# Five of the eight groups' x1 turned in 32x32 blocks by VectorE and moved through DRAM, in place of TensorE transposes

### What does this kernel compute?

```python
q, k, v = (split_heads(x @ w + b) for w, b in ((wq, bq), (wk, bk), (wv, bv)))
attn = softmax(q @ k.T * scaling + adj[:, None])      # 128 graphs, 8 heads, 128 x 128
x1 = rmsnorm(x + merge_heads(attn @ v) @ wo + bo, alpha1, gamma1)     # 128 x 384 for a graph
ff = silu(x1 @ w1 + b1) @ w2 + b2                      # 384 -> 1536 -> 384
out = layernorm(x + rmsnorm(x1 + ff, alpha2, gamma2))
```

### Which lines change?

For groups 1 to 5 (slots 3 to 7) TensorE's transposes of x1 are left out. VectorE instead transposes x1 in 32x32 blocks into `x1_blocks`, after the third `hidden_lo` of the slot. The sync engine stores them to DRAM in one transfer (384 KB) and, when that has landed, loads them in four transfers (96 KB each) into `x1T_raw`, so that block (i, q) comes to the place of block (q, i). The five transfers are issued behind `move_blocks` of the same slot. ScalarE makes x1T_hi and VectorE x1T_lo from `x1T_raw` in SBUF, in two pieces each, at the same places in their programs as before. Groups 0, 6 and 7 stay as they were. `scores` no longer waits for x1T_lo where PSUM isn't used for x1. Some semaphores of the norms are merged (`x1_scaled`, `y_scaled`, `stats_ready`: one for both graphs in place of two), with the same waits.

```diff
@@ -128,6 +128,8 @@
         probs = sb("probs", [P, PAIR, HEADS * P])
         ctxT = [sb(n, [P, PAIR, kd, P], F32R) for n in ("ctxT_hi", "ctxT_lo")]
         x1 = sb("x1", [P, 2, PAIR, d])
+        x1_blocks = sb("x1_blocks", [P, QUARTERS, PAIR, kd, TILE])
+        x1T_raw = sb("x1T_raw", [P, QUARTERS, PAIR, kd, TILE])
         x1T = [sb(n, [P, kd, toks], F32R) for n in ("x1T_hi", "x1T_lo")]
         h_raw, h = split_sb("h", H_RING, 2 * toks)
 
...
@@ -244,6 +248,14 @@
 
 
             return g < 2
+
+        def x1_by_dma(g):
+
+
+            return 1 <= g <= groups - 3
+
+        def x1_by_pe_through(g):
+            return 1 + sum(not x1_by_dma(before) for before in range(g))
 
         def slot_contexts(g):
 
...
@@ -309,6 +321,8 @@
                 slot(t)
 
         probs_dram = nc.dram_tensor("probs_blocks", (PAIR, P, QUARTERS, HEADS * TILE), F32, kind="Internal").ap()
+
+        x1_dram = nc.dram_tensor("x1_blocks_dram", (P, QUARTERS, PAIR * kd * TILE), F32, kind="Internal").ap()
 
         block = ctx.enter_context(nc.Block())
 
...
@@ -385,6 +399,20 @@
                         sp.dma_start(probs[j * TILE:(j + 1) * TILE, b].rearrange("p (i c) -> p i c", i=QUARTERS),
                                      probs_dram[b, :, j].rearrange("(i r) c -> r i c", r=TILE)).then_inc(
                                          blocks_loaded[b], 16)
+
+            def move_x1(g):
+
+                sp.wait_ge(x1_blocks_ready, g)
+                if g > 1:
+
+                    sp.wait_ge(x1T_loaded, 16 * QUARTERS * (g - 1))
+                    sp.wait_ge(x1T_lo, through(g - 1))
+                sp.dma_start(x1_dram, x1_blocks[:].rearrange("p q b c r -> p q (b c r)")).then_inc(
+                    x1_blocks_stored, 16)
+                sp.wait_ge(x1_blocks_stored, 16 * g)
+                for q in range(QUARTERS):
+                    sp.dma_start(x1T_raw[q * TILE:(q + 1) * TILE].rearrange("p i b c r -> p i (b c r)"),
+                                 x1_dram[:, q].rearrange("(i r) w -> r i w", r=TILE)).then_inc(x1T_loaded, 16)
 
             def store_y(g):
                 if g < last:
...
@@ -439,6 +467,8 @@
                     store_y(g_out)
                 if live(g_scores) and not blocks_by_pe(g_scores):
                     move_blocks(g_scores)
+                if x1_by_dma(t - LAG_ATTN):
+                    move_x1(t - LAG_ATTN)
                 if t == groups:
 
                     store_y(g_out)
...
@@ -522,7 +552,10 @@
                 if live(g_ff):
 
                     pool.wait_ge(h_lo[lo_first(t)], through(g_ff))
-                    pool.wait_ge(x1T_done, through(g_ff))
+                    if x1_by_dma(g_ff):
+                        pool.wait_ge(x1_blocks_ready, g_ff)
+                    else:
+                        pool.wait_ge(x1T_done, x1_by_pe_through(g_ff))
                     pool.tensor_tensor(x1[:, g_ff % 2], x1[:, g_ff % 2], row(B2),
                                        ALU.add).then_inc(x1_b2_ready, 1)
                 if t >= 2 and live(t + 1):
...
@@ -614,7 +647,7 @@
                     pe.wait_ge(probsT_ready[b], through(g - 1))
                 elif live(g - 1):
                     pe.wait_ge(scores_biased[b], through(g - 1))
-                if b == 0 and live(g + LAG_SCORES - LAG_FF):
+                if b == 0 and live(g + LAG_SCORES - LAG_FF) and not x1_by_dma(g + LAG_SCORES - LAG_FF):
                     pe.wait_ge(x1T_lo, through(g + LAG_SCORES - LAG_FF))
                 if g == 0 and b == 1:
                     for other in range(PAIR):
...
@@ -771,7 +804,7 @@
                 for m in range(steps - lag, together):
                     for b in range(PAIR):
                         down(g, m, b)
-                if live(g + LAG_FF - LAG_ATTN):
+                if live(g + LAG_FF - LAG_ATTN) and not x1_by_dma(g + LAG_FF - LAG_ATTN):
                     transpose_x1(g + LAG_FF - LAG_ATTN)
 
                 for b in range(PAIR):
...
@@ -850,7 +883,16 @@
                 act.activation(x1T[HI][:], xT_early[:], ACT.Copy).then_inc(early_hi, 1)
 
             def transposed_x1_hi(g):
-                act.wait_ge(x1T_done, through(g))
+                if x1_by_dma(g):
+                    act.wait_ge(x1T_loaded, 16 * QUARTERS * g)
+
+                    act.wait_ge(up_done[steps - 1], through(g - 1))
+                    for b in range(PAIR):
+                        e = act.activation(x1T[HI][:, :, b * P:(b + 1) * P].rearrange("p c (i r) -> p c i r", r=TILE),
+                                           x1T_raw[:, :, b].rearrange("p i c r -> p c i r"), ACT.Copy)
+                    e.then_inc(x1T_hi, 1)
+                    return
+                act.wait_ge(x1T_done, x1_by_pe_through(g))
                 act.activation(x1T[HI][:].rearrange("p c n -> p (c n)"), ps_att[0][:, 0:kd * toks],
                                ACT.Copy).then_inc(x1T_hi, 1)
 
...
@@ -1055,8 +1097,26 @@
                 dve.wait_ge(early_hi, 1)
                 dve.tensor_tensor(x1T[LO][:], xT_early[:], x1T[HI][:].bitcast(F32), ALU.subtract).then_inc(early_lo, 1)
 
+            def transpose_x1(g):
+                if g > 1:
+
+                    dve.wait_ge(x1_blocks_stored, 16 * (g - 1))
+                for b in range(PAIR):
+                    dve.wait_ge(x1_ready[b], through(g))
+                    e = dve.transpose(x1_blocks[:, :, b].rearrange("p q c r -> p c q r"), x1[:, g % 2, b, :])
+                e.then_inc(x1_blocks_ready, 1)
+
             def transposed_x1_lo(g):
                 dve.wait_ge(x1T_hi, through(g))
+                if x1_by_dma(g):
+                    for b in range(PAIR):
+                        e = dve.tensor_tensor(
+                            x1T[LO][:, :, b * P:(b + 1) * P].rearrange("p c (i r) -> p c i r", r=TILE),
+                            x1T_raw[:, :, b].rearrange("p i c r -> p c i r"),
+                            x1T[HI][:, :, b * P:(b + 1) * P].rearrange("p c (i r) -> p c i r", r=TILE).bitcast(F32),
+                            ALU.subtract)
+                    e.then_inc(x1T_lo, 1)
+                    return
                 dve.tensor_tensor(x1T[LO][:].rearrange("p c n -> p (c n)"), ps_att[0][:, 0:kd * toks],
                                   x1T[HI][:].rearrange("p c n -> p (c n)").bitcast(F32),
                                   ALU.subtract).then_inc(x1T_lo, 1)
...
@@ -1294,6 +1354,8 @@
                                 norm1(g_attn, 1)
                             if live(g_out) and g_out < last:
                                 layer_norm(g_out, 1)
+                        if m == 2 and x1_by_dma(g_attn):
+                            transpose_x1(g_attn)
                 if live(g_attn) and t > 2:
                     transposed_x1_lo(g_attn)
                 if t == 2:
...
```

More of the change, by code:

```diff
@@ L198, in build_layer @@
         rms1_ready = sems("rms1_ready", PAIR)
-        x1_scaled = sems("x1_scaled", PAIR)
+        x1_scaled = sem("x1_scaled")
         x1_ready = sems("x1_ready", PAIR)
@@ L202, in build_layer @@
         x1T_done, x1T_hi, x1T_lo = sem("x1T_done"), sem("x1T_hi"), sem("x1T_lo")
+        x1_blocks_ready, x1_blocks_stored, x1T_loaded = (
+            sem("x1_blocks_ready"), sem("x1_blocks_stored"), sem("x1T_loaded"))
         up_done = sems("up_done", steps)
@@ L215, in build_layer @@
         rms2_ready = sems("rms2_ready", PAIR)
-        y_scaled = sems("y_scaled", PAIR)
+        y_scaled = sem("y_scaled")
         y_summed = sems("y_summed", PAIR)
-        stats_ready = sems("stats_ready", PAIR)
+        stats_ready = sem("stats_ready")
         var_ready = sems("var_ready", PAIR)
@@ L1146, in norm1 @@
                                          scalar=inv_rms1[:, b:b + 1], in1=rows[:, ALPHA1, :],
-                                         op0=ALU.mult, op1=ALU.mult).then_inc(x1_scaled[b], 1)
-                dve.wait_ge(x1_scaled[b], through(g))
+                                         op0=ALU.mult, op1=ALU.mult).then_inc(x1_scaled, 1)
+                dve.wait_ge(x1_scaled, through(g, PAIR) - 1 + b)
                 dve.tensor_tensor(x1[:, g % 2, b, :], x1[:, g % 2, b, :], rows[:, GAMMA1, :],
@@ L1169, in last_alpha2 @@
                 dve.tensor_tensor(x1[:, last % 2, b, :], y[:, b, :], rows[:, ALPHA2, :],
-                                  ALU.mult).then_inc(y_scaled[b], 1)
+                                  ALU.mult).then_inc(y_scaled, 1)
             def norm2_and_stats(g, b):
@@ L1176, in norm2_and_stats @@
                                              in1=rows[:, ALPHA2, :], op0=ALU.mult,
-                                             op1=ALU.mult).then_inc(y_scaled[b], 1)
-                dve.wait_ge(y_scaled[b], through(g))
+                                             op1=ALU.mult).then_inc(y_scaled, 1)
+                dve.wait_ge(y_scaled, through(g, PAIR) - 1 + b)
                 if b == 0:
@@ L1187, in norm2_and_stats @@
                 dve.wait_ge(y_summed[b], through(g))
```

(4 more changed lines are left out.)

### Where does the old version spend its time?

The page is one execution under the profiler, slowest core; times in us unless marked ns, Lnnn a source line. Parts: engine busy times, 40 slices in busy tenths (PEclk is TensorE's granted clock), DMA queues, the critical chain, the costliest instruction groups (busy, mean ns, idle before and its releaser), DMA issues.

```text
span 375.2 us, 7912 instructions; the slowest of 8 cores (373.2 to 375.2 us)
## 1 busy us (share of the span) xinstructions
PE 361.5 (96%) x3151; PEld 352.1 (94%) x3151; DVE 251.4 (67%) x437; ACT 210.0 (56%) x576; POOL 122.9 (33%) x139
## 2 busy tenths in 40 slices
PE   7899989999999999999999999999999999999992
PEld 4899888999999999999999999999999999999991
DVE  2759888594389725986279833898459983765725
ACT  3647786973458544773529534585347922833620
POOL 1010735732513144301623116135121352432502
PEclk9999999999999999999999999999999999999997
DMA  6768648337104380254503454041631460110201
GB/s 166 236 167 241 152 86 282 100 74 213 26 16 105 101 224 9 59 107 174 114 2 98 87 180 88 16 104 24 200 69 42 154 157 2 45 42 2 84 2 42
DMA packets 27093, 38.34 MB, mean 102 GB/s; under 512 B 2864, under 2 KB 23472, under 8 KB 27056
## 3 DMA queue, kind: packets, MB, share of 16 engines
q1 hardware_dynamic: 27056, 37.83, 37.7%
HBM read 25.24 MB, written 9.44 MB: 92 GB/s over the span
## 4 chain that ended last, share of the span: by engine, by line
PE 89%; DVE 3%; ACT 3%; DMA 2%; SPq 1%; issue 0%; POOL 0%; POOLq 0%; ACTq 0%
PE ps_work L551 29%; PE ps_rows L754 27%; PE ps_att L551 9%; PE ps_rows L551 7%; PE ps_rows L700 6%; PE ps_att L641 5%; DMA wv_s_raw<-in_wv 2%; PE ps_work L604 2%; PE ps_work L608 2%; PE ps_att L586 1%; ACT probs L870 1%; SPq L403 1%; PE ps_att L700 1%; DVE neg_max L1079 1%; DVE probs L1074 1%; PE ps_att L572 1%
## 5 line engine op out<-in xcount | busy, mean ns | idle before, releaser
L1154 DVE TENSOR_TENSOR h_lo<-h_raw,h_hi 128x512 fp32r<-128x512 f32 x48 | 37.1, 783 | 53.9 <-ACT h_hi L928 53.9
L754 PE MATMUL ps_rows<-w_s_hi,h_lo 128*128 128x384 f32 x192 | 65.3, 340 | 0.0
L754 PE MATMUL ps_rows<-w_s_hi,h_hi 128*128 128x384 f32 x192 | 64.6, 337 | 0.0
L754 PE MATMUL ps_rows<-w_s_lo,h_hi 128*128 128x384 f32 x192 | 64.5, 336 | 0.0
L551 PE MATMUL ps_work<-x1T_hi,w_s_lo 128*128 128x256 f32 x228 | 64.4, 283 | 0.0
L551 PE MATMUL ps_work<-x1T_lo,w_s_hi 128*128 128x256 f32 x228 | 64.4, 283 | 0.0
L551 PE MATMUL ps_work<-x1T_hi,w_s_hi 128*128 128x256 f32 x228 | 64.0, 281 | 0.0
L923 ACT ACTIVATE h_raw<-ps_work,cols_s 128x256 f32<-128x256 f32 x76 | 31.8, 470 | 54.0 <-PE ps_work L551 51.6
L870 ACT ACTIVATE probs<-probs,neg_max 128x128 f32<-128x128 f32 x128 | 49.6, 392 | 19.8 <-DVE neg_max L1079 19.6
L551 PEld LDWEIGHTS ps_work<-x1T_hi,w_s_hi 128*128 128x128 f32 x228 | 43.3, 190 | 0.0
L551 PEld LDWEIGHTS ps_work<-x1T_lo,w_s_hi 128*128 128x128 f32 x228 | 42.8, 188 | 0.0
(11 more groups left out here) (181 smaller groups left out, 935.4 us busy)
## 6 DMA issues: line engine op xcount, KB each, us to landing
probs_blocks<-probs SPq DMA_DIRECT2D x12, 512.0 KB, 3.8
probs<-probs_blocks SPq DMA_DIRECT2D x48, 128.0 KB, 4.5
w_s_raw<-in_w SPq DMA_DIRECT2D x6, 768.0 KB, 10.7
x_in<-in_x SPq DMA_DIRECT2D x8, 384.0 KB, 3.4
x_last<-in_x SPq DMA_DIRECT2D x8, 384.0 KB, 3.2
xT_raw<-in_xT SPq DMA_DIRECT2D x7, 384.0 KB, 3.9
qk_last<-qk_flat SPq DMA_DIRECT2D x42, 64.0 KB, 2.4
out<-y SPq DMA_DIRECT2D x7, 384.0 KB, 2.7
```

The lines of the kernel that those rows point to most:

```text
L754: mm = pe.matmul(ps_rows[b][:, 0:d], h[sta][:, m % H_RING, at:at + P], w2_s[mov][:, 2 * m + j], start=(m == 0 and j == 0 and i == 0), stop ...
L1154: dve.tensor_tensor(h[LO][:, m % H_RING], h_raw[:, m % H_RING], h[HI][:, m % H_RING].bitcast(F32), ALU.subtract).then_inc(h_lo[m], 1)
```

### What were the times without the change?

| | before |
|---|---|
| median of 3 runs | 378.49 us |
| the profiled execution, time | 376.94 us |
| its span, slowest core (all: 373.2 to 375.2) | 375.2 us |
| TensorE busy | 361.5 us, 96% |
| VectorE busy | 251.4 us, 67% |
| ScalarE busy | 210.0 us, 56% |
| GpSimd busy | 122.9 us, 33% |
| granted TensorE clock, mean | 0.994 |
| DMA | 38.34 MB, q1 37.7% of 16 engines |
| TensorE on the chain that ended last | 89% |

### What was predicted before the run?

The prediction took TensorE (96% busy) to bound the kernel. Output_product starting about 3.8 us later in five slots, the transposes' saving already inside that, adds 19 us: 397 us, range 385 to 406.

### Faster or slower?

New time over old: 1.1185, so slower.

The change made the kernel slower: 425.88 us (median of six executions, 420.59 to 436.43) against 386.44 us for the kernel before in its six (377.86 to 397.25). The ratio is 1.1185, interval 1.1136 to 1.1234. The prediction was 397 us, 385 to 406: the right direction, but less than half of the loss.

A forecast was written before the change was run, and what follows sets the result against it.

The forecast's parts named there:

- the price of a slot: At output_product in each of five slots: it starts about 3.8 us later than before the change, 19 us in all.
- What the transposes are worth: On TensorE's chain of waits: six transposes fewer save 0.66 us a slot, 3.3 us in five; VectorE's transposes cost nothing.
- The chain and its slack: Late loads hold x1T_hi, then x1T_lo, residual2 and ctxT_lo before output_product; at most half a microsecond of slack.
- When the loads land: In the queue: probabilities' loads handed out until 181.11, store of x1 landed at 184.5, its four loads at 189 to 190.
- The strongest way to the other side: Queue faster than thought: everything lands before the last copy of h, only the saved 3.3 us show, about 375 us.

### Why was the prediction right in its chain and wrong in its size?

The main cause, first: x1T_hi on ScalarE and x1T_lo on VectorE keep their places in the programs but now wait for the last of five transfers. Both engines work in order and ctxT_lo stands behind them, so TensorE, which had no slack there, waited five times, 26.8 us in all on a core that otherwise kept its clock, and came back from four of the waits at half its clock. With only those two copies moved into the next slot, behind the ctxT copy and the first residual, and all transfers and operations kept, cores that kept their clock spanned 374.1 to 376.2 us in place of 406.2 to 412.5, against 373.2 to 375.2 us before the change. The Trainium skill, in "PSUM — Partial Sum Buffer", section "Engine vs sequencer instructions", calls the queues of ScalarE, VectorE and GpSimd strict FIFO. These traces agree: VectorE stood at x1T_lo for 33.6 us in five waits, with the second residual, which needs nothing of that tile, behind it.

The step that failed is the price of a slot. The prediction added 3.8 us to each of five slots, 19 us in all, as lateness of the loads alone. On a core that kept its clock, the least delayed one, the change cost 32.0 us of span, and the kernel's time rose by 11.85%, some 45 us. Step by step:

- **What the transposes are worth (right).** The forecast was 0.66 us a slot, 3.3 us in all, and nothing for VectorE's own transposes. With the copies out of the way the slot is 43.14 us long, against 43.80.
- **The chain and its slack (right).** It said that late loads hold ScalarE, then VectorE's x1T_lo, second residual and ctxT_lo, with at most half a microsecond of slack in front of the output product. From x1T_hi to the output product the changed kernel takes 8.3 us, the one before 8.8: the chain moved as a block.
- **When the loads land (too early by about 1 us).** The forecast had x1T_hi start 8 to 9 us after the queue had handed out the probabilities' loads. On core 5 it was 9.6 to 9.7 us in the three middle slots (7.9 and 8.7 in the first and the last): in one of them the store took 4.2 us until the loads could be issued, not 3.4, and the last load landed 3.9 us after its issue. The waits were 1.5, 5.6, 5.5, 5.7 and 8.5 us, 5.4 on average, where the forecast implies 4.5 (3.8 and the 0.66 by which TensorE arrives earlier): 4.5 us over five slots.
- **TensorE's speed after a wait (left out of the sum).** The sum took TensorE as coming back at full speed. The output product ran at a granted clock of 0.50 behind four of the five waits on core 5, and took 5.2 to 5.9 us in place of 3.32, 9.0 us in all. Waits of 26.8, and 9.0, less 3.3, are 32.5 us; the span rose from 374.3 to 406.3, by 32.0. On core 7, which also kept its clock, 30.3 and 11.1 less 3.3 are 38.1 us, and the span rose from 373.2 to 412.5, by 39.3. With one group through DRAM in place of five, 6.4 and 1.5 less 0.7 are 7.2 us, and the span of core 5 was 382.0, 7.7 more. These two terms alone put cores that kept their clock at or above the upper end of the range, 406.
- **That the slowest core decides (left out of the sum).** The cores that kept their clock already differ by 6 us. And the slowest core, 418.8 us, ran at a clock of 0.81 from about 11 to 167 us and was 10 us behind before any wait of the change could act, so its additional time was not made by the waits in that execution. Two other cores fell to 0.81 right after a wait. Other executions of the changed kernel were slower still, up to 436.43 us. The kernel before has such executions too (377.86 to 397.25 us). The range held nothing for this; that the time came out at 425.88 us is in part the chance of which cores fall, and when.
- **The strongest way to the other side (did not happen).** It was that everything lands before the last copy of h, for about 375 us. The loads landed on average 6.5 us after ScalarE was ready for them (32.5 us in five waits). With the store issued ahead of the probabilities' loads the loss fell to a ratio of 1.069 and the wait to 3.5 us a slot, so the place in the queue is a part of the lateness and not all of it.
- **How much of the slow restart is real loss (open).** With 24 unused products in the wait, the output product was back at 3.13 to 3.45 us, but cores that kept clear of 0.81 spanned only about 3 us less (median 404.5 against 407.8). The unused products outlasted some of the waits, and the transfers took longer in that run, for a reason not found. So the 9.0 us are on the chain of waits of the changed kernel, but were not shown to come back in full when the clock is held.

### What carries over to other kernels?

When data takes a longer road, moving its consumer in the program matters more than the road: an engine that works in order and stands at the late tile delays everything behind it, even what has nothing to do with that tile. Here the place of two copies, needed only half a slot later, was worth over 30 us of 406. Read from the trace how many microseconds before the critical operation the old producer ended, and compare that with the sum of queue order, store, load and landing; if the latter is larger, put the copy where the tile is needed and not where it used to be made. And price a wait of TensorE of several microseconds at its length plus the slow restart (5.5 us and some 2 us here). On eight cores the slowest one decides, so let the range hold the spread over cores and executions that the kernel before already shows.

### What did the runs show of the hardware that was not expected?

- **A third clock, 0.81, that comes on some cores and goes again.** With one group through DRAM, core 7 ran at 1.00 until its one wait, at 0.50 through it, and at 0.81 from 208 to beyond 300 us; core 5 passed such a wait and stayed at 1.00. It came on cores 0 and 1 together and 6 and 7 together and cost 18 to 21 us of span (400.4 to 402.4 against 381.5 to 382.4), and by the mean clocks all five executions of that kernel had such cores. With the copies moved into the next slot, it came on cores 2 and 3 alone, from about 292 us, after the one wait that was left. But a wait is neither needed nor enough: in the changed kernel cores 2 and 3 fell to 0.81 at about 11 us, ahead of all added waits, and with the store issued ahead of the probabilities' loads eight cores passed five waits each in the profiled execution and none fell. The level 0.50 came once without a wait as well: on core 3 of the changed kernel it stood at 0.50 from 116 to 118 us, though TensorE had been busy from 110 us on. The kernel before has executions with such cores too (a pair at a mean clock of 0.92 with 391.6 us, beside others at 373.6). What decides which cores fall, and when, was not tested. The Trainium skill, in "TensorE: Matmul & The Clock Gate", Part 1, describes a limiter that takes a whole die to 13/16, which is 0.81, under dense load on three cores. The level agrees, but in these traces pairs of a die were at 0.81 beside pairs at 1.00, and in the profiled execution of the kernel before all eight cores had a mean clock of 0.993 to 0.997 with TensorE 96% busy.
- **Small loads behind large ones.** On core 5 four loads of 96 KB were there 2 to 4 us after the last issue when 4 to 5 us of store lay between them and eight loads of 128 KB, and 4.5 to 5.2 us after it when issued directly behind those. Issuing earlier gained less than the time by which it was earlier.
